# q's and k's products moved ahead of the second mixing in a fused attention and mixture-of-experts kernel

**Profiler page.** The page is one execution under the profiler, slowest core; times in us unless marked ns, Lnnn a source line. Parts: engine busy times, 40 slices in busy tenths (PEclk is TensorE's granted clock), DMA queues, the critical chain, the costliest instruction groups (busy, mean ns, idle before and its releaser), DMA issues.

```text
span 381.0 us, 8626 instructions
## 1 busy us (share of the span) xinstructions
PE 316.5 (83%) x2898; PEld 220.4 (58%) x2898; DVE 268.4 (70%) x597; ACT 203.2 (53%) x334; POOL 212.4 (56%) x174
## 2 busy tenths in 40 slices
PE   0767788797979797647999999999999999999930
PEld 0545566675757575433566666766666666666620
DVE  3575588797979685898976989876666666666430
ACT  3337678887978686603455654444444444444320
POOL 6136578696968774313455556555555566655331
PEclk9969899999999898865999999999999999999995
DMA  7866376749484556892134324233333223233200
GB/s 246 268 196 116 128 161 234 171 165 223 142 194 158 175 146 167 293 337 65 56 86 85 56 34 64 49 58 60 59 59 60 53 48 58 46 56 52 36 6 0
DMA packets 29257, 44.40 MB, mean 117 GB/s; under 512 B 6592, under 2 KB 23104, under 8 KB 28832
## 3 DMA queue, kind: packets, MB, share of 16 engines
q1 hardware_dynamic: 21728, 34.38, 31.0%
q0 software_dynamic: 7488, 9.48, 15.6%
HBM read 29.06 MB, written 9.37 MB: 101 GB/s over the span
## 4 chain that ended last, share of the span: by engine, by line
DMA 41%; PE 21%; issue 11%; ACT 9%; SPq 8%; DVE 7%; POOL 1%; POOLq 1%; DVEq 0%; ACTq 0%
DMA out<-y_out,scatter_rows 17%; DMA out<-xn,scatter_rows 14%; PE ps L789 10%; DMA region_a<-region_q 8%; SPq L337 6%; PE ps L873 4%; ACT ffn_w_hi L450 3%; PE ps L839 2%; ACT region_w L451 2%; PE ps L837 2%; DMA constants<-in_consts 2%; ACT x2T L508 1%; PE ps L798 1%; SPq L351 1%; DMA region_x<-token_rows,gather_rows 1%
## 5 line engine op out<-in xcount | busy, mean ns | idle before, releaser
L789 PE MATMUL ps<-ffn_w_hi,xn 128*128 x312 | 100.8, 385 | 0.3 <-ACT xn L587 0.3
L744 POOL DMA_INDIRECT out<-y_out,scatter_rows x24 | 37.9, 1581 | 39.7 <-DMA out<-y_out,scatter_rows 15.8
L789 PE MATMUL ps<-ffn_w_lo,xn 128*128 x156 | 60.0, 385 | 0.0
L734 POOL DMA_INDIRECT region_x<-token_rows,gather_rows x39 | 41.7, 1070 | 32.1 <-DVE region_w L1538 11.1
L789 PE MATMUL ps<-ffn_w_hi,region_w 128*128 x312 | 57.5, 273 | 2.0 <-DVE region_w L1551 1.5
L652 POOL TENSOR_TENSOR ffn_w_lo<-region_w,ffn_w_hi 128x1024 f16<-128x1024 f32 x22 | 46.9, 2133 | 10.2 <-ACT region_w L451 10.2
L789 PEld LDWEIGHTS ps<-ffn_w_hi,xn 128*128 128x128 f16 x312 | 30.9, 99 | 34.2 <-issue 2.5
L1538 DVE SCALAR_TENSOR_TENSOR region_w<-ps,region_a 128x512 f32<-128x512 f32 x78 | 50.3, 686 | 0.0
L581 ACT ACTIVATE region_w<-ps 128x512 f16<-128x512 f32 x39 | 23.3, 596 | 48.6 <-PE ps L1035 48.5
L789 PE MATMUL ps<-ffn_w_lo,region_w 128*128 x156 | 42.5, 273 | 0.0
L1534 DVE COPY slot_gate<-region_x 128x1 f32 x39 | 6.0, 154 | 47.5 <-PE ps L789 47.0
(11 more groups left out here) (182 smaller groups left out, 724.3 us busy)
## 6 DMA issues: line engine op xcount, KB each, us to landing
region_w<-in_wffn SPq DMA_DIRECT2D x24, 512.0 KB, 4.6
region_a<-region_q SPq DMA_DIRECT2D x48, 128.0 KB, 3.4
region_a<-in_bffn SPq DMA_DIRECT2D x2, 1920.0 KB, 7.9
region_a<-in_y SPq DMA_DIRECT2D x8, 256.0 KB, 4.0
out<-region_x SPq DMA_DIRECT2D x8, 256.0 KB, 5.2
token_rows<-x2h SPq DMA_DIRECT2D x8, 256.0 KB
region_x<-in_x SPq DMA_DIRECT2D x1, 1792.0 KB, 10.8
region_a<-in_bffn SPq DMA_DIRECT2D x1, 1280.0 KB, 7.0
```

What stands on the lines that cost most here:

```text
L734: pool.indirect_dma_start(xg[q], None, table, bass.IndirectOffsetOnAxis(ap=idx_g[:, i:i + 1], axis=0),).then_inc(xg_in[q], 16)
L744: pool.indirect_dma_start(out_flat[0:known, :], bass.IndirectOffsetOnAxis(ap=idx_s[:, i:i + 1], axis=0), yo[place(i)], None, bounds_check= ...
L789: mm = pe.matmul(dst, left(a, k), right(c, k), start=(n == 0), stop=(n == 3 * kts - 1))
```

**Starting point.**

| | before |
|---|---|
| median of 3 runs | 381.26 us (379.63 to 383.39) |
| profiled execution | 382.78 us, span 381.0 us |
| busy in the span | PE 83%, DVE 70%, POOL 56%, ACT 53% |
| one step, 75.03 to 92.20 us | PE 14.68, DVE 14.42, ACT 14.24, POOL 13.67 us busy; granted clock 1.00 |
| chain of that step | DMA into the stacks 23.1%, SP's issues of them 17.6% |

**Task.**

```
# B=8 samples, T=256 tokens, D=256; attention: 8 heads of 32; FFN: 8 experts of 512, top 2
def xattn(x, y):
    q, k, v = heads(x @ Wq.T + bq), heads(y @ Wk.T + bk), heads(y @ Wv.T + bv)
    logits = einsum('bhqd,bhkd->bhqk', q, k) / sqrt(HD) + causal
    ctx = einsum('bhqk,bhkd->bhqd', softmax(logits), v)
    return merge(ctx) @ Wo.T + bo
def moe(x):
    topv, topi = top_k(x @ Wg.T, 2);  w = softmax(topv)
    h = silu(x @ W1[e].T + b1[e]) * (x @ W2[e].T + b2[e])   # each expert e
    return sum over the 2 chosen e of w[e] * (h @ W3[e].T + b3[e])
x = x + tanh(g_xattn) * xattn(layernorm(x), ctx_1024)
x = x + tanh(g_ffn) * moe(layernorm(x))
```

**Patch.** On PE, `q_mul` and `k_mul` of sample `b + 1` move ahead of `r_turn`, the second `mix`, `r_mul` and the second `shift_turn`. On ACT, the high halves of q and k move ahead of the second `shift_out`, and `split_chunk(b, 1)` moves behind that `shift_out`. On DVE, `x_turn_out` and both `qk_low` move ahead. On SP, the four high transfers of the stacks go ahead of the second `shift`, and the two low ones behind it. POOL's order stays.

```diff
 # SP
-                if has(b):
+                if final(b):
                     shift(b, 1, q)
-                if final(b):
                     return
 ...
-                    stack(0, q_stack[1 - q], b + 1, 1 - q)
-                    stack(1, k_stack[1 - q], b + 1, 1 - q)
+                    stack(0, q_stack[1 - q], b + 1, 1 - q, (HI, HI))
+                    stack(1, k_stack[1 - q], b + 1, 1 - q, (HI, HI))
+                    shift(b, 1, q)
+                    stack(0, q_stack[1 - q], b + 1, 1 - q, (LO,))
+                    stack(1, k_stack[1 - q], b + 1, 1 - q, (LO,))
 # ACT
                     split_chunk(b, 0)
+                if has(b + 1):
+                    qk_high(0, b + 1)
                 if has(b - 1):
                     ctx_high(b - 1, 0)
+                if has(b + 1):
+                    qk_high(1, b + 1)
                 if has(b - 2):
                     x2_turn_out(b - 2)
-                if has(b):
+                if final(b):
                     split_chunk(b, 1)
-                    shift_out(b, 1)
-                if has(b + 1):
-                    qk_high(0, b + 1)
+                shift_out(b, 1)
+                if not final(b):
+                    split_chunk(b, 1)
                 if has(b - 1) and not final(b):
                     ctx_high(b - 1, 1)
-                if has(b + 1):
-                    qk_high(1, b + 1)
 # PE
-                if has(b - 2) and has(b):
+                if has(b + 1):
+                    q_mul(b + 1)
+                    k_mul(b + 1)
+                if has(b - 2):
                     r_turn(b - 2)
                 if has(b - 1):
                     mix(b - 1, 1, 1 - q)
-                if has(b - 2) and not has(b):
-                    r_turn(b - 2)
-                if has(b + 1):
-                    q_mul(b + 1)
-                if has(b - 2) and not final(b - 1):
+                if has(b - 2):
                     r_mul(b - 2)
                 if has(b):
                     shift_turn(b, 1)
-                if has(b + 1):
-                    k_mul(b + 1)
 # DVE
+                if has(b + 1):
+                    x_turn_out(b + 1)
                 if has(b - 1):
                     denominators(b - 1, 0)
                     context(b - 1, 0)
-                if has(b + 1):
-                    x_turn_out(b + 1)
 ...
+                qk_low(0, b + 1)
+                qk_low(1, b + 1)
                 if has(b - 1):
                     denominators(b - 1, 1)
                     context(b - 1, 1)
-                if has(b + 1):
-                    qk_low(0, b + 1)
                 if has(b - 2):
                     logit_out(b - 2)
-                if has(b + 1):
-                    qk_low(1, b + 1)
```

More of the change, by code:

```diff
@@ L330, in load_chunk, with stack @@
                              wffn[bass.ds(c, 1)].rearrange("a p n -> (a p) n")).then_inc(w_in[buf], 16)
-            def stack(which, dst, b, q):
+            def stack(which, dst, b, q, parts=(HI, HI, LO)):
                 high_done, low_done, places = ((q_hi, q_st, (0, 2, 1)), (k_hi, k_st, (0, 1, 2)))[which]
-                for place, part in zip(places, (HI, HI, LO)):
+                for place, part in zip(places if parts[0] == HI else places[2:], parts):
                     sp.wait_ge(low_done if part == LO else high_done, b + 1)
```

**After the run.** Run time went up by 4.0%.

| | before | after |
|---|---|---|
| median | 382.32 us (4 runs) | 397.29 us (4 runs, 396.45 to 398.48) |
| ratio | | 1.0401, 95% interval 1.0329 to 1.0473 |
| profiled execution, span | 382.78 us, 381.0 us | 396.94 us, 395.1 us |

The change made the kernel 15 us slower. Medians of the kernel before vary between sessions (382.32, 382.99 and 384.68 us), so the ratios, in which disturbed executions are left out, are the fairer comparison.

A forecast was written before the change was run, and what follows sets the result against it. The stacks bound a middle step at 17.2 us; the change's loop would take 19.1. Five full steps lose 9.5 us, step 0 gives back about 1.5: net 8 us slower, 389.3 us, between 381.5 and 395.

The forecast's parts named there:

- The direction and the loop: Slower by over 1%, chance 0.75: second exponential to second exponential, through k's product, takes 19.1 us against 17.2.
- weight chunk: On ACT, in the loop: the weight chunk, now behind the second shift, takes 2.0 us.
- The last third: Loop's end on ACT: context's high half 0.4, first exponential 1.45, wait for transposed scores 1.45, second exponential 1.45 us.
- The stacks off the path: SP's tail of transfers into the stacks, shortened by four issues, some 2.6 us, no longer bounds the step.
- Step 0 gives back 1.5 us: In step 0, which has no mixing, the shorter tail of transfers should save about 1.5 us.
- Five full steps lose 1.9 us each, 9.5 in all: Each of the five full steps grows from 17.2 to 19.1 us, some 1.9 us, 9.5 us together.
- The expert blocks are only moved: The expert blocks, as a whole, are only moved in time; no gain or loss was counted there.

**Why the prediction was right in its cause and wrong in its size.**

**The main cause.** k's product needs the low half of y, which POOL finishes 8.0 us after the previous step's second exponential. The change put the second mixing, the shift and the exponentials behind that product, and so closed a loop that takes 19.3 us a step, where the stacks had set 17.2. In each of the five full steps after the change PE waits 1.2 us for y's low half, and no wait of PE is ended by a transfer. Of the 14.1 us by which the span of the profiled execution grew, this loop makes 9.1, half clock in three of the steps 4.5 and the first two steps 3.7; 3.3 came back behind the steps.

Runs that moved single pieces show the price of that wait in single steps, not in the kernel's time. With y's low half put earlier on POOL in the changed kernel, the one step that neither the clock nor SP lengthened fell from 19.31 to 17.97 us; the kernel took 396.5 us, almost as before, since in three other steps SP's shift, sent behind four transfers, landed last, and in a fourth the output product ran at half clock. With k's product alone moved ahead of the second mixing in the kernel before, it took 397.1 us, ratio 1.0385, against 1.0401 with the whole change; the wait then made the two full steps at a granted clock of 1.00 19.5 us long, while the three others, at 0.91 to 0.92 and 19.6 to 20.3 us, had no such wait. With y's low half also put earlier on POOL there, the one full step at clock 1.00 took 18.05 us. The kernel then took 392.9 us, but the traces put that gain behind the attention steps, where its cause stays open.

**The direction and the loop: right.** The prediction summed the loop to 19.1 us; the two steps at the better clock took 19.31. Term by term, forecast and measured: y's low half 8.0 and 7.97 (exponential's end at 99.95, half's at 107.92); k's product 1.4 and 1.48; transposes 0.6 and 0.45; mixing 1.44 and 1.44; router product, shift turn and shift out 0.9 and 0.76 (111.33 to 112.09); weight chunk 2.0 and 1.9. The last third ran along another branch than forecast: not first exponential, wait and second exponential, but the context's low half on POOL (0.68), the output product (1.49) and the scores, so that 3.35 us lay between the start of the context's low half and the second exponential (114.46 to 117.81) where 2.9 had been taken. That the sum came within 0.2 us is partly luck: this branch was 0.45 us longer, and the transposes, the shift and the weight chunk were together 0.4 shorter.

**The stacks off the path: right for the full steps.** In the five full steps after the change no wait of PE was ended by a transfer into the stacks; before, five such waits in the same steps took 9.5 us.

**Step 0 gives back 1.5 us: wrong.** The second exponential of step 0 ended at 40.82 us against 37.72 before, 3.1 later, so this term was 4.6 us off and had the wrong sign. The prediction saw only the four issues fewer behind the shift. It missed that the shift now stands behind four high transfers on SP (issued at 33.51 us instead of 31.25), so that its own landing (36.97 us) ended a PE wait of 4.44 us, and that PE then ran at half clock. Putting that shift back ahead in step 0 alone did not help, since the stacks then ended the step (399.5 us).

**Five full steps lose 1.9 us each, 9.5 in all: too small.** The step that failed is that the clock was taken as unchanged: the sum has no term for it and gives no reason. Between the second exponentials of step 1 and step 6 lie 87.4 us before and 101.1 after, 13.6 more. Five steps of 19.3 would be 96.6, so the loop makes 9.1 of it, close to the forecast. The other 4.5 are three steps of 20.6 to 21.0 us, all with a granted clock of 0.92 where the two others had 0.97 and 1.00. In them the output product, which follows 2.20 us of idle PE, took 2.7, 2.5 and 2.7 us instead of 1.5. With 16 needless products in that gap all five full steps came down to 19.3 us at clock 1.00. In that trace this shows the clock as the cause of the long steps; the kernel's time did not fall with it (397.0 us), as the profiled execution lost 5.0 us from the first scatter (a transfer of the expert blocks' results) to the end, for a reason that stays open. The interval from step 0 to step 1, for which the prediction had no term, took 19.2 us instead of 18.6.

**The expert blocks are only moved: nearly right.** At step 6's second exponential the kernel was 17.4 us late (3.1, 0.6 and 13.6). By the landing of the first gather, 188.4 us against 173.3, 2.3 of it were back: before, the last scores also had to wait for the stacks after that exponential, and after the change they did not. From there to the end another 1.0 us was regained, and the span grew by 14.1 us where 8 had been forecast. The two terms that failed, step 0 (4.6 us off) and the clock (4.5), add up to more than the miss; the 3.3 us regained behind the steps, forecast at nothing, hid part of them.

**What to carry to other kernels.**

Before a product is moved ahead in an engine's order, look up when its last operand is ready and what will now stand behind it. Slack that the product had in its old place turns into a wait for everything after it. In a pipeline whose steps repeat, sum the loop from one instruction of a step to the same instruction of the next, through all engines: here that sum, from rows of the old kernel, met the new step within 0.2 us, though in part by luck, while a chain that starts at the last transfer shows only the limit that the change removes. A new gap on PE can have a second price, the clock, and a fix can move the limit to a path that was almost as long. Judge a fix by the part of the trace that it was meant to shorten as well as by the kernel's time: here a run was 4.2 us faster than another although its steps ended no earlier.

**What the runs showed of the hardware that was not expected.**

The same gap does not always cost the clock. After the change PE was idle for 2.20 us ahead of the output product in each of the five full steps; in two the twelve products went on at full pace (1.48 and 1.49 us, 2.4 GHz), and in three they ran at half pace for all or most of their length (2.74, 2.49 and 2.74 us, 1.2 GHz; granted clock of these stretches 0.50 to 0.56). The page "TensorE: Matmul & The Clock Gate" of the Trainium skill, Part 1, names these two levels and says that the throttled one is the default, which activity releases; the traces agree, as the granted clock of all five steps was 1.00 once products filled the gap.

A small transfer is not quick. The shift, 2 KB, issued on SP right behind four transfers of 128 KB, landed 3.46 us after its issue began in step 0 after the change, and 4.39 to 5.15 us after it in three steps of the changed kernel with y's low half earlier on POOL. The transfers of 128 KB took 3.6 and 4.3 us at the median in these two runs. How much of the shift's time comes of standing behind them is not shown: with step 0's shift sent ahead of them, the trace gives only that it had landed within 3.3 us.
